# A windowed-attention block on one core: the projection's bias goes to TensorE, its readers go to PSUM, and two pieces of VectorE work move

### What does this kernel compute?

```
a   = attention(layernorm(x)) @ Wo + bo
x1  = x + layernorm(a)
y   = real(ifft(fft(x1) @ w)) + bias        # a 256 x 256 product, once the matrix is formed
out = x1 + layernorm(y)
```

### Which lines change?

- The projection's bias is split once, in stage 1, into three bf16 parts that stand in 32 rows each (`bo_parts`); one more matmul with a matrix of 1/32 (`share`) adds them to psY. VectorE's add into `att` goes, and so does `att`.
- ScalarE's square with its sum and VectorE's `x1` read psY itself. The feed-forward product and the projection wait for the square (`att_squared`) and for `x1` in place of `att_read`.
- `x1` comes first in VectorE's slot. The five shift steps, which stood together at the head of the slot after a pair's last maxima, are split: three at the end of that pair's last slot, two a slot or more later (`S_KEY0`).
- Centring of Wo and of the biases moves from the last chunk of stage 1 to the head of chunk 5.

```diff
+S_KEY0 = NG + 1
-S_ATT = 11
...
         def body(c, par, use, last):
+            if c == N1 - 3:
+                centre_weights()
+                split_bias()
             if not (last and par == 1):
                 norm(c + 1, 1 - par, use + par)
...
-                if last and par == 1 and w == 0:
-                    centre_weights()
...
+        def split_bias():
+
+            rest, parts = b["bo_all"], b["bo_parts"]
+            dve.wait_ge(s["centred"], DC + 2)
+            nc.vector.tensor_copy(parts[:, :], rest[0:96, :]).then_inc(s["bias_split"], 1)
+            dve.wait_ge(s["bias_split"], 1)
+            for at in (32, 64):
+                nc.vector.tensor_tensor(rest[at:at + 32, :], rest[at:at + 32, :], parts[at:at + 32, :], ALU.subtract)\
+                    .then_inc(s["bias_split"], 1)
+            dve.wait_ge(s["bias_split"], 3)
+            for at in (32, 64):
+                nc.vector.tensor_copy(parts[at:at + 32, :], rest[at:at + 32, :]).then_inc(s["bias_split"], 1)
+            dve.wait_ge(s["bias_split"], 5)
+            nc.vector.tensor_tensor(rest[64:96, :], rest[64:96, :], parts[64:96, :], ALU.subtract).then_inc(s["bias_split"], 1)
+            dve.wait_ge(s["bias_split"], 6)
+            nc.vector.tensor_copy(parts[64:96, :], rest[64:96, :]).then_inc(s["bias_split"], 1)
+            nc.vector.memset(b["share"][:, :], 1.0 / 32).then_inc(s["bias_split"], 1)
+            nc.vector.memset(b["off_zero"][:, :], -(EPS / D) ** 0.5).then_inc(s["bias_split"], 1)
...
@@ the feed-forward product, TensorE
                 after(pe, "ff_read", n)
-                after(pe, "att_read", base + before(k, S_FF, S_WO, last))
+                pe.wait_ge(s["att_squared"], base + before(k, S_FF, S_WO, last))
...
@@ the projection, TensorE
-                after(pe, "att_read", n)
+                if n:
+                    pe.wait_ge(s["x1_done"], n)
                 after(pe, "ff_read", base + before(k, S_WO, S_FF, last))
                 for c in range(DC):
-                    op = nc.tensor.matmul(b["psY"][:, 0:D], oT[:, c, :], b["wo"][:, c, :], start=(c == 0), stop=(c == DC - 1))
-                op.then_inc(s["wo_done"], 1)
+                    nc.tensor.matmul(b["psY"][:, 0:D], oT[:, c, :], b["wo"][:, c, :], start=(c == 0), stop=False)
+                nc.tensor.matmul(b["psY"][:, 0:D], b["share"][:, :], b["bo_parts"][:, :], start=False, stop=True)\
+                    .then_inc(s["wo_done"], 1)
...
@@ VectorE's step
+            if (k := at(slot, S_X1, first, last)) is not None:
+                n, p = base + k, k % 2
+                dve.wait_ge(x_in[k % 4], (i * 2 + k // 4 + 1) * 16)
+                after(dve, ("rstd_done", 0), n + 1)
+                nc.vector.scalar_tensor_tensor(x1[:, k % 4, :], b["psY"][:, 0:D], rs[:, 0, p:p + 1], xin[:, k % 4, :],
+                                               ALU.mult, ALU.add).then_inc(s["x1_done"], 1)
...
-                if g == 0 and (k - 1 + LEAD) % BF == BF - 1 and not (first and k == 0) and (k == 0 or ahead(k - 1, last)):
-                    find_shifts(i, k - 1 + LEAD)
...
-            if (k := at(slot, S_ATT, first, last)) is not None:
-                n, p = base + k, k % 2
-                after(dve, "wo_done", n + 1)
-                nc.vector.tensor_tensor(att[:, p, 0:D], b["psY"][:, 0:D], b["bo_all"][:, :], ALU.add).then_inc(s["att_read"], 1)
-            if (k := at(slot, S_X1, first, last)) is not None:
-                n, p = base + k, k % 2
-                dve.wait_ge(x_in[k % 4], (i * 2 + k // 4 + 1) * 16)
-                after(dve, ("rstd_done", 0), n + 1)
-                nc.vector.scalar_tensor_tensor(x1[:, k % 4, :], att[:, p, 0:D], rs[:, 0, p:p + 1], xin[:, k % 4, :],
-                                               ALU.mult, ALU.add).then_inc(s["x1_done"], 1)
+            if (k := at(slot, S_KEY0, first, last)) is not None and k % BF == BF - 1 and (k < 0 or ahead(k, last)):
+                shift_key0(i, k + LEAD)
+            if main(slot):
+                k, g = main(slot)
+                if g == NG - 1 and (k + LEAD) % BF == BF - 1 and ahead(k, last):
+                    find_shifts(i, k + LEAD)
...
@@ ScalarE's step
             if (k := at(slot, S_SQ1, first, last)) is not None:
-                after(act, "att_read", base + k + 1)
-                square(att[:, k % 2, :], squares[:, 0, k % 2, :], ss[:, 0, k % 2:k % 2 + 1]).then_inc(s["att_squared"], 1)
+                after(act, "wo_done", base + k + 1)
+                square(b["psY"][:, 0:D], squares[:, 0, k % 2, 0:D], ss[:, 0, k % 2:k % 2 + 1], b["off_zero"][:, :])\
+                    .then_inc(s["att_squared"], 1)
```

More of the change, by code:

```diff
@@ L144, in build @@
         off_mean = sb("off_mean", [P, NT])
+        off_zero = sb("off_zero", [P, 1])
+        bo_parts = sb("bo_parts", [3 * 32, D], BF16)
+        share = sb("share", [3 * 32, P], BF16)
         ones = sb("ones", [P, P])
@@ L218, in stage1 @@
         "v_done", "part1_done", "left_done", "part2_done", "part3_done", "v_copied", "ones_set", "zeros_set", "gap_set", "half_set", "bias_set", "ordered", "h0_set", "rows_done", "row0_set", "prod_done", "first_sum", "first_set",
-        "gs_copied", "sums_done", "means_done", "centred", "rows_in", "g_done", "g_copied",
+        "gs_copied", "sums_done", "means_done", "centred", "bias_split", "rows_in", "g_done", "g_copied",
         "ident_in", "re_in", "im_in", "weights_in", "bias_in", "wv_in", "consts_in", "pads_out", "passed")}
@@ L557, in stage2 @@
     x1 = sb("x1", [P, 4, D])
-    att = sb("att", [P, 2, D + 1])
     yff = sb("yff", [P, 2, D + 1])
@@ L591, in stage2 @@
     CREDIT = {"exp_done": 2, "pv_done": 4, "ov_done": 1, "t1_done": 1, "osum_done": 2,
-              "e2_done": 1, "e3_done": 3, "wo_done": 1, "ff_done": 1, "att_read": 1, "ff_read": 3,
+              "e2_done": 1, "e3_done": 3, "wo_done": 1, "ff_done": 1, "ff_read": 3,
               "eg_done": 2, "gp_done": 8}
@@ L611, in stage2 @@
         "wo_done",
-        "att_read",
         "att_squared",
@@ L939, in find_shifts @@
             after(dve, "a_read", NG * (i * BODY + km) + NG)
-            less = ngsc[:, bass.ds(i * BODY + km - 1, BF), :]
-            nc.vector.tensor_tensor(nshift[:, :, :], nmax[:, fp], less, ALU.min).then_inc(s["shift_step"], 1)
+            nc.vector.tensor_tensor(nshift[:, :, :], nmax[:, fp], less(i, km), ALU.min).then_inc(s["shift_step"], 1)
             after(dve, "shift_step", 5 * f + 1)
@@ L946, in find_shifts, with less, shift_key0 @@
                 .then_inc(s["shift_step"], 1)
+        def less(i, km):
+            return ngsc[:, bass.ds(i * BODY + km - 1, BF), :]
+        def shift_key0(i, km):
+            f, fp = i * RING + km // BF, km // BF % 2
             after(dve, "shift_step", 5 * f + 3)
@@ L951, in find_shifts @@
             after(dve, "eg_done", f - 1)
-            nc.vector.tensor_tensor(earg[:, fp], shift[:, :, :], less, ALU.subtract).then_inc(s["shift_step"], 1)
+            nc.vector.tensor_tensor(earg[:, fp], shift[:, :, :], less(i, km), ALU.subtract).then_inc(s["shift_step"], 1)
         def centre_rows():
@@ L1015, in step @@
                 after(dve, ("rstd_done", 1), n + 1)
-                if k == BODY:
+                if last and k >= LEAD:
                     after(dve, "res_done", n - 1)
@@ L1050, in _ @@
                 find_shifts(0, m)
+                shift_key0(0, m)
             if m == 1:
@@ L1124, in _ @@
         stage1_stored(act, b)
-        act.wait_ge(s["eps_set"], 2)
+        act.wait_ge(s["eps_set"], 1)
         bodies(step)
@@ L1174, in _ @@
         stage1_stored(pool, b)
-        for tile in (att, yff):
-            nc.gpsimd.memset(tile[:, :, D:D + 1], (EPS * D) ** 0.5).then_inc(s["eps_set"], 1)
+        nc.gpsimd.memset(yff[:, :, D:D + 1], (EPS * D) ** 0.5).then_inc(s["eps_set"], 1)
         key0_part(0, 0)
```

### What does the profiler show before the change?

How to read it: one execution, slowest core, us unless ns; L and a number is a source line. 1 busy time by engine, 2 the same in 40 slices (tenths; PEclk the granted TensorE clock), 3 DMA queues, 4 the chain that set the end, 5 groups by cost and what they waited for, 6 DMA issues and landing times.

```text
span 475.6 us, 14553 instructions
## 1 busy us (share of the span) xinstructions
PE 418.5 (88%) x5610; PEld 277.2 (58%) x5610; DVE 336.1 (71%) x666; ACT 273.3 (57%) x680; POOL 287.7 (60%) x426
## 2 busy tenths in 40 slices
PE   2889999799465697999899999999999999999994
PEld 1645555455232465666666666666666667677652
DVE  7687777575777457668778777778777787784453
ACT  1355555545000365677676766777767677688933
POOL 6024444253300356687777877778778778789944
PEclk9999999999675589999999999999999999999999
DMA  7617789999599719679598797897987976418201
GB/s 222 175 47 225 229 254 278 324 274 229 184 178 198 157 37 169 119 139 171 147 159 151 156 166 150 153 168 163 152 159 164 177 149 127 135 49 251 86 12 44
DMA packets 86088, 77.59 MB, mean 163 GB/s; under 512 B 8835, under 2 KB 82948, under 8 KB 86020
## 3 DMA queue, kind: packets, MB, share of 16 engines
q1 hardware_dynamic: 80164, 70.73, 66.8%
q10 hardware_dynamic: 5856, 5.94, 6.2%
HBM read 54.81 MB, written 21.57 MB: 161 GB/s over the span
## 4 chain that ended last, share of the span: by engine, by line
PE 52%; DVE 13%; issue 6%; ACT 1%; POOL 0%; POOLq 0%; DVEq 0%; ACTq 0%
PE psV L816 12%; PE psB L803 11%; DVE nmax L925 7%; PE psA L773 7%; PE psY L896 6%; PE psY L856 4%; PE psT L863 3%; PE psA L780 3%; PE psX L846 1%; DVE osum L989 1%; PE psX L907 1%; PE psX L871 1%; DVE nshift L941 1%; PE psA L880 1%; DVE rden L992 1%
## 5 line engine op out<-in xcount | busy, mean ns | idle before, releaser
L1087 ACT ACTIVATE prob<-psB 128x512 f32<-128x512 f32 x256 | 139.4, 598 | 63.3 <-PE psB L803 63.0
L925 DVE TENSOR_REDUCE nmax<-psA 128x4 f32<-128x768 f32 x120 | 114.4, 953 | 55.6 <-PE psA L780 55.5
L1160 POOL TENSOR_SCALAR_AFFINE_SELECT prob<-prob 128x512 f32<-128x512 f32 x128 | 81.5, 637 | 83.7 <-ACT prob L1087 83.1
L816 PE MATMUL psV<-prob,v_st 128*17 128x128 f32 x2048 | 83.5, 277 | 1.4 <-issue 1.4
L1164 POOL TENSOR_SCALAR_AFFINE_SELECT prob<-prob 128x512 f32<-128x512 f32 x128 | 84.7, 662 | 0.0
L803 PE MATMUL psB<-q_st,k_st 113*128 113x128 bf16 (+1 forms) x1024 | 81.7, 224 | 1.0 <-issue 1.0
L803 PEld LDWEIGHTS psB<-q_st,k_st 113*128 113x128 bf16 (+1 forms) x1024 | 59.1, 99 | 28.7 <-issue 24.5
L1133 POOL TENSOR_TENSOR rs<-ss,minus_half 128x1 f32<-128x1 f32 x99 | 59.1, 609 | 11.6 <-ACT squares L1071 11.6
L773 PE MATMUL psA<-k_st,q_st 49*64 49x192 bf16 x960 | 44.9, 262 | 21.7 <-DVE nmax L925 14.6
L432 POOL TENSOR_TENSOR part<-left,part 128x1024 bf16<-128x1024 f32 x16 | 34.1, 2128 | 48.7 <-DVE part L359 48.7
L816 PEld LDWEIGHTS psV<-prob,v_st 128*17 128x17 f32 x2048 | 46.5, 97 | 23.4 <-issue 19.8
(11 more groups left out here) (150 smaller groups left out, 665.2 us busy)
## 6 DMA issues: line engine op xcount, KB each, us to landing
k_st<-k_parts SPq DMA_DIRECT2D x26, 288.0 KB
v_st<-v_rows SPq DMA_DIRECT2D x16, 408.0 KB, 7.5
q_parts<-part SPq DMA_DIRECT2D x16, 384.0 KB, 3.8
k_parts<-part SPq DMA_DIRECT2D x8, 768.0 KB, 4.2
q_st<-q_parts SPq DMA_DIRECT2D x26, 192.0 KB
k_st<-k_parts SPq DMA_DIRECT2D x26, 192.0 KB
v_rows<-vrow SPq DMA_DIRECT2D x8, 544.0 KB, 6.1
xin<-in_L_attn_x SPq DMA_DIRECT2D x33, 128.0 KB, 6.3
```

Of the source, the lines that this page charges most:

```text
L816: op = nc.tensor.matmul(b["psV"][32 * hq:32 * hq + DV, g * P:g * P + P], v_st[:, r, j + t, 4 * g + hq, :], prob[:, g, hq, t, :], start=(t ...
L925: nc.vector.tensor_reduce(out=nmax[:, fp, j, :].rearrange("p (a h) -> p a h", a=2)[:, :, 2 * g:2 * g + 2], in_=psum[:, :, 0:2 * AW].rearra ...
L1087: nc.scalar.activation(prob[:, g, 2 * (u % 2):2 * (u % 2) + 2, :, :].rearrange("p h t n -> p (h t n)"), b["psB"][u % 2][:, :], ACT.Exp).th ...
L1160: nc.gpsimd.affine_select(out=prob[:, g, :, 0, :], in_=prob[:, g, :, 0, :], pattern=[[0, 4], [-1, P]], compare_op=ALU.is_ge, fill=0.0, bas ...
```

### How fast was the old version?

| | us |
|---|---|
| median of 3 runs | 478.86 (477.83 to 481.07) |
| the profiled execution | 477.33, span 475.6 |
| PE busy | 418.5 (88%) |
| DVE busy | 336.1 (71%) |
| POOL busy | 287.7 (60%) |
| ACT busy | 273.3 (57%) |

### What did the forecast say?

The prediction took TensorE to bound the second part, while first-part chunks follow VectorE. It summed 478.9 + 41 (wait) + 4 (bias matmul) - 6 (VectorE) + 3 (centring) = 520.9 us, lowered to 518 for hidden waits, range 506 to 528.

### Faster or slower?

The edit cost 7.9% of the run time.

The changed kernel takes 516.96 us (median of 4 runs, 516.44 to 518.88), against 479.25 us before: a ratio of 1.079, 95% interval 1.0745 to 1.0839. The profiled execution took 516.89 us, with a span of 515.2 us.

What follows compares the result with a forecast made beforehand.

Steps and rivals of the forecast that it cites:

- The forecast of 41 us for the wait: Second part: feed-forward product waits for ScalarE's square behind two exponentials; TensorE idles 1.45 to 1.5 us in 28 blocks, about 41 us.
- The 3 us for other waits that the new one would hide: Second part: the new wait may hide other short waits, so the sum of 520.9 us was lowered to 518 us.
- The 4 us for the bias matmul: Projection: one added bf16 pass over 256 columns in each of 33 tiles costs under 9 us, taken as 4.
- No more than 6.9 us can come back from the shift steps and the add: VectorE, second part: losing the add and splitting shift steps returns at most TensorE's 6.9 us wait for maxima; 6 taken.
- +3 us for centring in chunk 5: First part: centring and bias split delay chunk 5's next normalisation about 6 us; last chunk returns about 3; net +3.
- The counter-case: Second part: TensorE's stall leaves ScalarE ahead, square is in time, VectorE's 6 us outweighs bias's 4: about 476 us; no separate chance.

### Why was the prediction right, and where its terms were not?

**What made the kernel 37.7 us slower: a wait on the wrong side of two exponentials.** The prediction said 518 us, the kernel took 517.0. The feed-forward product writes one half of a PSUM tile whose other half holds the next tile's projection. It used to wait for VectorE's read of that half, which was done a slot before. Now it waits for ScalarE's square, and ScalarE's program puts the square behind two exponentials of the same slot, whose scores TensorE has only just made. So TensorE makes the scores, stands for two exponentials and a square, and only then runs a product that had all its data. The trace names the wait 31 times, 45.0 us in all. That one wait, put alone into the kernel before, took it from 480.4 to 509.4 us; the square moved ahead of the exponentials, in the changed kernel, took it from 517.0 to 476.9 us. Nothing else was touched in either, so this is shown. The wait alone costs 29.0 us of the 37.7. The rest lies in the bias matmul (0.11 us a tile), in blocks that are some 0.07 us longer still, in a lower clock for short times, and in the last tiles; no run parts these from each other, except for the matmul.

The Trainium skill, in PSUM — Partial Sum Buffer, under "PSUM bank collisions raise a hardware error", says why such a wait stands there at all: an engine's access is to be guarded by bank and quadrant, not by address. No run here tried it without a guard. The Trainium skill, in PSUM — Partial Sum Buffer, under "Engine vs sequencer instructions", says that ScalarE's queue is strictly first in, first out. This case's traces agree: the projection had ended at 307.65 us, but the square started only at 312.13, behind two exponentials that started at 311.16 (their spans in the profile overlap it by 0.11 us).

**The forecast of 41 us for the wait** (28 blocks of 1.45 to 1.5 us; a block is four slots, the work on one tile, and its length the distance from one feed-forward product to the next) was the right mechanism, read from where the square's sum ended in the trace before. The delay was a little longer: 1.66 us, since the product starts 0.15 us after the square's sum is read and that sum is done 1.54 us after the start of the exponentials, where it was 1.48 before. 28 times that is 46 us. Three of the last five products waited too, 1.0 us each; from the 28th product to the 33rd the kernel took 3.1 us more than before.

**The 3 us for other waits that the new one would hide** were too few. With the new wait alone put into the kernel before, every block without VectorE's shift steps grew by 1.62 us, but every block with them by only 0.58. So it hid 1.04 us in every second block, and the kernel grew by 29.0 us where the sum for the wait alone was 41.

**The 4 us for the bias matmul** held: in a kernel with the square ahead of the exponentials, blocks without this matmul are 0.11 us shorter (9.05 and 9.14 in place of 9.16 and 9.25), 3.6 us in 33 tiles. The price of a float32 instruction, 0.27 us, from which the prediction had its bound of 9 us, would have been too high by more than half.

**"No more than 6.9 us can come back from the shift steps and the add"** failed; it is the term that was most mis-sized. The bound was the total that the view of waits names for the maxima between 180 and 440 us. But before the change a block with the shift steps took 9.91 us and one without took 8.78. With 0.09 us for two transposes taken off, the steps cost 1.04 us, in 14 pairs of tiles: about 14.6 us, an estimate from these blocks. The view names only the idle time just ahead of the instruction; the rest was in a second wait, for the normalised attention output (4.0 us in all), and in idle time short of a full wait. Put together again in a kernel with a short wait, the steps cost 10.3 us (487.4 against 477.1). Under the long wait they cost nothing in the blocks, as those of the kernel with the wait alone show (10.40 and 10.49 us, 0.09 apart as without them). So from the first product on, the changed kernel gained nothing from the split that the wait would not have hidden; what the split gave back beyond that lies before the first product.

**"+3 us for centring in chunk 5"** had one half wrong, and its total is not settled. It was a delay of 6 us for the next normalisation, less 3 given back in the last chunk. The 6 came from VectorE's steady pace of 11.02 us a chunk, but the chunk in question was unlike it. There VectorE had stood idle for 4.16 us, waiting for its load of x, and centring mostly filled that: the next normalisation started 1.8 us later, not 6. In the pair of traces TensorE's first scores of stage 2 then came 2.2 us later (129.23 against 127.02), close to the forecast. But the kernel with the wait alone, whose stage 1 is that of before, had them at 129.45, and four more kernels with the stage 1 of after had them between 127.97 and 128.88. So the term lies within the 2.4 us by which one and the same stage 1 varies. Part of that goes with the clock: between 95 and 105 us the granted clock was 1.00 before, 0.89 with the wait alone and 0.78 after. With centring and split both put back into the last chunk these scores came at 132.15 us in place of 128.31, and the kernel took 2.2 us more (479.2 against 476.9).

**The gain before the first product** came behind stage 1, so it isn't the centring's, and it goes in the main with the shift steps. The first feed-forward product came 2.0 us earlier than before, at 194.09, since the way to it from the first scores of stage 2 had become 4.2 us shorter (64.86 against 69.05). In a kernel with the stage 1 of after and the steps together again that way took 67.78 us; with the steps split and the same pause on the way it took 64.70, 3.1 us less. The rest of the 4.2 goes with that pause of TensorE, for which the profile names no cause: 5.25 us before, 2.48 after.

**The counter-case**, that ScalarE is ahead by the time it matters and the square comes early (476 us), was wrong for a plain reason: in that slot ScalarE's exponentials wait for the scores that TensorE makes just before the product (a marked wait of 0.34 us), so it can't be ahead. The kernel with the square ahead of the exponentials comes near that state, and took 476.9 us.

**What the sum left out** is TensorE's clock. Granted clocks are means over a stretch, in which 1.00 is the level of 2.4 GHz and 0.50 that of 1.2 GHz. After, it was 0.94 from 200 to 230 us and from 410 to 440, and 0.69 in the last 15 us, against 1.00, 1.00 and 0.94 over the like stretches before. Two blocks took 12.2 us in place of 10.6 and 10.7, about 3 us together, and the last product took 2.07 us in place of 1.13. The clock and the longer wait (some 8 us more than the 41, with the last products) roughly offset what the shift steps gave back beyond the forecast (14.6 us in place of 6). So 518 us against 517.0 is partly luck: the largest term had the right cause and nearly the right size, and the errors of the others cancelled. With the square ahead of the exponentials, which leaves 0.25 us of the delay in each block, the rest of the change measured 0.996 of the time before, whose interval (0.9916 to 1.0001) just reaches no change.

### What carries over to other kernels?

When a semaphore is exchanged for another engine's, ask not only whether that engine has the time, but what stands ahead of the signal in its program order, and whether that in turn waits for the engine that now waits. Here the scores, two exponentials and the square of one slot stood in a row before the product, and nothing of it could overlap. To size what a delay costs in a pipelined loop, measure the distance between the same instruction in successive rounds, with and without it: it gave 1.04 us where the marked waits gave 0.75. And a pace taken from neighbouring rounds says nothing of the idle time in the one that a change fills.

### What did the runs show of the hardware?

- A bf16 matmul of 96 rows and 256 columns behind float32 ones has a span of 0.27 us in the profile and lengthens the block by 0.11 us (blocks of 9.16 and 9.25 us with it, 9.05 and 9.14 without).
- ScalarE's square with a sum takes 0.48 to 0.50 us for 256 columns read from PSUM with a bias tile, 0.51 us for 256 columns of x1 in SBUF with a bias tile, and 0.42 us for 257 columns in SBUF without one. So the read from PSUM is not what makes it longer than before; the bias tile goes with the longer time, but no run changes it alone. The sum is read within 0.2 us after, and TensorE started 0.15 us after that.
- The granted clock fell for a short time in the changed kernel at about 215 us, after TensorE had stood for 1.50 us (1.00 from 212 to 214, 0.50 from 216 to 218 and 1.00 again from 219 to 220). The kernel with the wait alone, with waits of 1.44 us in each block, shows 1.00 from 200 to 440 us. Two kernels that differ only in the place of the square each have a pause of 2.07 us at about 371 us: in one the clock was 0.67 from 371 to 374 us and the block took 13.05 us, in the other it stayed at 1.00 and the block took 11.50. What sets off the falls stays open.
